# Count build of a graph network: one-hots made once per edge tile, four-node groups that address a ring slot by register, and the dense product cut in pieces of seven windows

## The edit

A tile's one-hots no longer depend on the group that uses them: VectorE makes, once per tile, a joint one-hot of source window and `dst & 3` (392 columns) and a key one-hot of 640 columns, which holds source remainder and the group's distance from the group that the tile before ended in. Both go to a ring of 8 slots of 1160 fp16 values in SBUF. The group is now four nodes (1600 groups). TensorE's first matmul of a group takes the tile already at hand, with a key column block that moves by 128 per group; then it loops over the tiles that begin in the group, with the slot's address from registers. Two groups fill one eviction, so there are 800 evictions as before. The half products of 49 windows are now pieces of 7, one after each turn but the first two of each 16; in these two a small matmul stands in as a mark. The tables of tiles per group change to steps per group and per 16 groups; an order check of the tiles is added.

```diff
-SUB = 8
-SETS = 4
-STRIDE = 1024
-TURNS = P // SUB
+SUB = 4
+PER_EVICT = 2
+TURNS = P // (SUB * PER_EVICT)
+TURNS_A_CHUNK = TURNS // 2
+CHUNK = TURNS_A_CHUNK * PER_EVICT
...
+KEYS = 5
+KEY_COLUMNS = KEYS * P
+TILE_ROW = JOINT + KEY_COLUMNS + P
+TILE_RING = 8
+QUIET_TURNS = 2
+DENSE_STEP = WINDOWS // (TURNS - QUIET_TURNS)
...
             def evict(i, h, t):
-                act.wait_ge(main_used, i * (2 * TURNS) + (h * TURNS + t + 1 + SETS))
+                act.wait_ge(counted, i * (2 * TURNS) + (h * TURNS + t + 1))
...
-            def joint_hot(to, sub, t):
-                return nc.vector.tensor_scalar(to, iota_joint, sub_start[:, bass.ds(sub, 1)], joint_of[:, bass.ds(t, 1)],
-                                               ALU.add, ALU.is_equal)
-            def extra_hots(a, sub, t):
-                turn = dve.snap(extra_turn[a], min_val=1, max_val=1 << 16)
-                dve.wait_ge(extra_used[a], turn)
-                tile_hots(src_extra[a], iota_main[:, :, 0:EXTRA], src_rem[:, bass.ds(t, EXTRA)])
-                for k in range(EXTRA):
-                    made = joint_hot(joint_extra[a][k], sub, t + k)
-                made.then_inc(extra_ready[a], 1)
-                dve.reg_add(extra_turn[a], extra_turn[a], 1)
...
+            def make_tile():
+                t = dve.snap(tile, min_val=0, max_val=TILES - 1)
+                row = (t & (TILE_RING - 1)) * TILE_ROW
+                dve.wait_ge(tile_done, t + 1)
+                nc.vector.tensor_scalar(tile_ring[:, bass.ds(row, JOINT)], iota_tile[:, 0:JOINT], joint_of[:, bass.ds(t, 1)],
+                                        None, ALU.is_equal)
+                nc.vector.tensor_scalar(tile_ring[:, bass.ds(row + JOINT, KEY_COLUMNS)], iota_tile, key_of[:, bass.ds(t, 1)],
+                                        None, ALU.is_equal).then_inc(tile_ready, 1)
+                dve.reg_add(tile, tile, 1)
+
+            def chunk_tiles(j):
+                n = dve.snap(steps_regs[j], min_val=0, max_val=TILES - 1)
+                with dve.If(n > 0):
+                    with dve.Fori(0, n):
+                        make_tile()
...
-            def joint_tile(to, sources, joint, k, first):
-                for c in range(2):
-                    m = nc.tensor.matmul(to[:, c, :], sources[:, :, k], joint[k][:, c * (JOINT // 2):(c + 1) * (JOINT // 2)],
-                                         start=first, stop=True, skip_group_check=not first)
-                return m
...
+            def tile_product(to, at, key_at, first):
+                return nc.tensor.matmul(to, tile_ring[:, bass.ds(at + key_at, P)], tile_ring[:, bass.ds(at, JOINT)],
+                                        start=first, stop=True, skip_group_check=not first)
+
+            def sub_product(to, steps):
+                pe.reg_alu(key, key, P, ALU.add)
+                pe.reg_alu(key, key, JOINT + KEY_COLUMNS, ALU.min)
+                tile_product(to, pe.snap(row, min_val=0, max_val=(TILE_RING - 1) * TILE_ROW),
+                             pe.snap(key, min_val=JOINT, max_val=JOINT + KEY_COLUMNS), True)
+                n = pe.snap(steps, min_val=0, max_val=TILES - 1)
+                with pe.If(n > 0):
+                    with pe.Fori(0, n):
+                        pe.reg_add(tile, tile, 1)
+                        t = pe.snap(tile, min_val=1, max_val=TILES - 1)
+                        at = pe.snap((t & (TILE_RING - 1)) * TILE_ROW)
+                        pe.wait_ge(tile_ready, t + 1)
+                        tile_product(to, at, JOINT, False).then_inc(tile_done, 1)
+                        pe.reg_mov(row, at)
+                        pe.reg_mov(key, JOINT)
+
+            def dense_step(i, h, part):
+                for q in range(part * DENSE_STEP, (part + 1) * DENSE_STEP):
                     d = nc.tensor.matmul(ps_dense[:, h, :], count_ring[:, h, q, :], parts[:, q, :],
                                          start=(q == 0), stop=(q == WINDOWS - 1))
-                if part == 1:
-                    d.then_inc(dense_ready, 1)
+                    if q == part * DENSE_STEP:
+                        d.then_inc(counted, 1)
+                    if q == WINDOWS - 1:
+                        d.then_inc(dense_ready, 1)
+
+            def mark(a):
+                nc.tensor.matmul(ps_mark[a], iota16[:, 0:P], iota16[:, 0:4], start=True, stop=True).then_inc(counted, 1)
...
             def build_and_first_layer():
                 at = Pass(pe, FUSED)
+                pe.wait_ge(tile_ready, 1)
                 with pe.Fori(0, PAIRS) as i:
                     for j in range(SLOTS):
-                        with pe.Fori(0, 2) as q:
-                            subs(i * (2 * P // SUB // SETS) + j * 2 + q)
-                        if j < 2:
-                            with pe.If(i > 0):
-                                dense_part(earlier(i), 1, j)
-                        else:
-                            dense_part(i, 0, j - 2)
+                        h = j // 2
+                        pe.load(steps_regs, sub_steps[0:1, bass.ds((i * SLOTS + j) * CHUNK, CHUNK)])
+                        for u in range(TURNS_A_CHUNK):
+                            turn = j % 2 * TURNS_A_CHUNK + u
+                            pe.wait_ge(sub_copied, i * (2 * TURNS) + (h * TURNS + turn + 1))
+                            for a in range(PER_EVICT):
+                                sub_product(ps_count[turn % 2][:, a, :], steps_regs[u * PER_EVICT + a])
+                            if turn < QUIET_TURNS:
+                                mark(turn % 2)
+                                continue
+                            if turn == QUIET_TURNS:
+                                pe.wait_ge(sub_copied, i * (2 * TURNS) + (h * TURNS + 2))
+                                pe.wait_ge(dense_taken, i * 2 + (h + 1))
+                                pe.sem_inc(pe_turn, 1)
+                            dense_step(i, 1 - h, turn - QUIET_TURNS)
                         with pe.If(i < at.rounds):
                             whole_block(at, i, j, ps_more_fused[j % 2])
```

More of the change, by code:

```diff
@@ L27 @@
 I32 = mybir.dt.int32
+I16 = mybir.dt.int16
 ALU = mybir.AluOpType
@@ L65 @@
 EPS = 1e-5
-assert BLOCKS % SLOTS == 0 and SUB * WINDOWS <= STRIDE and (P // SUB) % SETS == 0 and WINDOWS % GROUP == 0 and GROUPS % 2 == 0 and HEAD % 2 == 0 and P // SUB // SETS == 4
+assert BLOCKS % SLOTS == 0 and JOINT <= 512 and WINDOWS % GROUP == 0 and GROUPS % 2 == 0 and HEAD % 2 == 0
+assert DENSE_STEP * (TURNS - QUIET_TURNS) == WINDOWS and RING_WORDS + TILES <= HEAD_NODES and TILE_RING & (TILE_RING - 1) == 0
 def PROJECT(p):
@@ L103, in gnn_program @@
         sumT = sbuf("sumT", [P, SUMS])
[L104 to L110, removed]
+        tile_words = sumT[:, 0:RING_WORDS]
+        tile_ring = tile_words.bitcast(F16)
+        joint_of = sumT[:, RING_WORDS:RING_WORDS + TILES]
+        key_of = sbuf("key_of", [P, TILES])
         wide = sbuf("wide", [P, WINDOWS * 3 * D // 2])
@@ L154, in gnn_program @@
         split_low = [s[:, BLOCK_TILES * 2 * D:].rearrange("p (k n) -> p k n", n=D) for s in split]
-        range_p = cut(msg_flat, 0, 2 * BLOCKS)
-        range_p1 = cut(msg_flat, 2 * BLOCKS, 2 * BLOCKS)
+        clamped = cut(msg_flat, 0, BLOCKS)
+        lowest = cut(msg_flat, BLOCKS, BLOCKS)
+        highest = cut(msg_flat, 2 * BLOCKS, BLOCKS)
+        unordered = cut(msg_flat, 3 * BLOCKS, 1)
         stage_fn = sbuf("stage_fn", [P, 2, GROUP * P])
         stage_flat = stage_fn[:, :, :].rearrange("p h n -> p (h n)")
[L160 to L166, removed]
+        iota_tile = cut(stage_flat, 0, KEY_COLUMNS // 2).bitcast(F16)
         dst_lo = sumT[:, 0:TILES].bitcast(I32)
         dst_hi = sumT[:, TILES:2 * TILES].bitcast(I32)
[L169 to L172, removed]
+        tile_most = sumT[:, HEAD_NODES:HEAD_NODES + TILES]
+        tile_least = sumT[:, HEAD_NODES + TILES:HEAD_NODES + 2 * TILES]
+        tile_minus = sumT[:, HEAD_NODES + 2 * TILES:HEAD_NODES + 3 * TILES]
+        tile_base = dst_lo
+        sub_count = sumT[0:1, HEAD_NODES:HEAD_NODES + SUBS]
+        sub_end = sumT[0:1, HEAD_NODES + SUBS:HEAD_NODES + 2 * SUBS]
+        sub_tmp = sumT[0:1, HEAD_NODES + 2 * SUBS:HEAD_NODES + 3 * SUBS]
+        sub_first = sumT[0:1, 0:SUBS].bitcast(I32)
+        sub_last = sumT[0:1, SUBS:2 * SUBS].bitcast(I32)
         tmp = sbuf("tmp", [P, GROUP, D])
@@ L189, in gnn_program @@
         more = sbuf("more", [1, BLOCKS], I32)
-        sub_table = sbuf("sub_table", [1, 2 * (SUBS + SETS)], I32)
-        by_sets = sub_table[:, 0:2 * SUBS].rearrange("a (s two k) -> a s two k", two=2, k=SETS)
-        sub_tile, sub_more = by_sets[:, :, 0, :], by_sets[:, :, 1, :]
+        sub_steps = sbuf("sub_steps", [1, SUBS + CHUNK], I16)
+        chunk_steps = sbuf("chunk_steps", [1, CHUNKS + SLOTS], I32)
         found = sbuf("found", [P, TURNS])
@@ L222, in gnn_program @@
         ps_deg = ps[:, 0, 0:WINDOWS]
-        ps_sub = ps[0:1, 4:6, 0:P // SUB // 2 * HEAD]
```

(153 more changed lines are left out.)

107 lines of the change are left out of this document (52 added, 55 removed).

## What the kernel has to compute

```python
def _gcn_conv(x, W, b, src, dst, norm):          # three times, with relu between
    h = x @ W
    msg = h[src] * norm[:, None]                 # norm = dinv[src] * dinv[dst]
    return jax.ops.segment_sum(msg, dst, num_segments=N) + b

def _L1_gnn_ref(x, edge_basis, src, dst, ...):   # once, after the three
    hv = x @ W_pre.T + b_pre
    filt = edge_basis @ W_rad.T + b_rad
    h = jax.ops.segment_sum(hv[src] * filt, dst, num_segments=N)
    return silu(h @ W_post.T + b_post)
```

## The kernel as it stood

| | |
|---|---|
| time, median of 3 runs | 5848.98 us (5843.95 to 5850.11) |
| span of the profiled execution | 5845.3 us |
| TensorE busy | 4378.9 us (75%) |
| VectorE busy | 2819.8 us (48%) |
| ScalarE busy | 946.0 us (16%) |
| GpSimd busy | 2940.3 us (50%) |

### Profiler output for the unedited kernel

The page is one execution under the profiler, slowest core; times in us unless marked ns, Lnnn a source line. Parts: engine busy times, 40 slices in busy tenths (PEclk is TensorE's granted clock), DMA queues, the critical chain, the costliest instruction groups (busy, mean ns, idle before and its releaser), DMA issues.

```text
span 5845.3 us, 111101 instructions
## 1 busy us (share of the span) xinstructions
PE 4378.9 (75%) x31388; PEld 3515.8 (60%) x31389; DVE 2819.8 (48%) x8076; ACT 946.0 (16%) x2182; POOL 2940.3 (50%) x3031
## 2 busy tenths in 40 slices
PE   4657777888888888999689995566666666666665
PEld 3432344555555568999689995455555555555555
DVE  8978777777777764222342223422222222222225
ACT  0011233444455541000110000100000000000002
POOL 0021234455400004777547774177777777777772
PEclk9989999999999987999689996566566666666665
DMA  1000111122211113555135552022222222222221
GB/s 35 0 28 16 43 45 60 60 70 65 72 57 68 68 46 125 178 177 175 24 126 180 179 179 43 29 46 47 46 47 46 47 46 47 46 47 47 46 47 32
DMA packets 158668, 407.12 MB, mean 70 GB/s; under 512 B 67564, under 2 KB 80940, under 8 KB 139124
## 3 DMA queue, kind: packets, MB, share of 16 engines
q1 hardware_dynamic: 62068, 305.32, 14.8%
q0 software_dynamic: 96256, 98.76, 8.8%
HBM read 307.53 MB, written 96.33 MB: 69 GB/s over the span
## 4 chain that ended last, share of the span: by engine, by line
PE 36%; POOL 26%; issue 20%; DVE 11%; DVEq 5%; DMA 1%; SPq 0%; ACT 0%; POOLq 0%; ACTq 0%
POOL rows_flat L511 26%; PE ps L1281 14%; PE ps L1261 6%; PE ps L1382 5%; PE ps L1395 5%; PE ps L1253 5%; DVE sumT L986 4%; DVE hot L699 2%; DVE stage_fn L695 1%; PE ps L1239 1%; DVEq L1061 1%; DVEq L695 1%; DVE hot L1219 1%; DVEq L986 1%; DVE hot L689 0%
## 5 line engine op out<-in xcount | busy, mean ns | idle before, releaser
L511 POOL DMA_INDIRECT rows_flat<-table,row_stage x3008 | 2895.4, 963 | 1723.4 <-issue 1611.5
L1261 PE MATMUL ps<-hot,msg_flat 128*64 128x160 f32 x3136 | 810.1, 446 | 716.5 <-DVE msg_flat L807 716.5
L1261 PEld LDWEIGHTS ps<-hot,msg_flat 128*64 128x64 f32 x3136 | 651.7, 216 | 831.2 <-issue 731.0
L1382 PE MATMUL ps<-sumT,stage_fn 128*128 128x392 f16 x3976 | 859.8, 336 | 334.0 <-DVE sumT L986 193.3
L986 DVE TENSOR_SCALAR sumT<-stage_fn,sub_start,sumT 128x784 f16<-128x784 f16 x1988 | 890.9, 481 | 5.4 <-issue 4.4
L1382 PEld LDWEIGHTS ps<-sumT,stage_fn 128*128 128x128 f16 x3976 | 311.8, 98 | 861.1 <-issue 563.4
L1281 PE MATMUL ps<-wide,ring 128*128 128x192 bf16 x9800 | 826.4, 247 | 0.0
L591 ACT ACTIVATE ring<-ps 128x784 fp8e4<-128x784 f32 x800 | 657.1, 822 | 1004.9 <-PE ps L1382 976.9
L1281 PEld LDWEIGHTS ps<-wide,ring 128*128 128x128 fp8e4 x9800 | 803.8, 98 | 22.7 <-issue 22.7
L689 DVE TENSOR_SCALAR hot<-iota,dst_rel 128x160 f32<-128x160 f32 x3008 | 702.1, 304 | 227.2 <-issue 183.6
L807 DVE TENSOR_TENSOR msg_flat<-rows_flat,ps 128x512 f32<-128x512 f32 x196 | 134.7, 687 | 1009.1 <-DMA rows_flat<-table,row_stage 1008.7
(11 more groups left out here) (146 smaller groups left out, 2145.4 us busy)
## 6 DMA issues: line engine op xcount, KB each, us to landing
ring<-counts SPq DMA_DIRECT2D x100, 1568.0 KB
counts<-ring SPq DMA_DIRECT2D x50, 1568.0 KB, 6.3
rows_flat<-table,row_stage POOLq DMA_INDIRECT x3008
ring<-in_radial SPq DMA_DIRECT2D x196, 200.0 KB
table<-node SPq DMA_DIRECT2D x56, 224.0 KB, 1.9
out<-node SPq DMA_DIRECT2D x13, 224.0 KB
ring<-in_dst SPq DMA_DIRECT2D x1, 784.0 KB
ring<-in_src SPq DMA_DIRECT2D x1, 784.0 KB
```

The source lines that it names most:

```text
L511: nc.gpsimd.indirect_dma_start(out=rows[:, j, k * D:(k + 1) * D], out_offset=None, in_=table[:, :], in_offset=bass.IndirectOffsetOnAxis(ap ...
L1261: s = nc.tensor.matmul(to, of, mats[:, k, :], start=(k == 0), stop=(k == BLOCK_TILES - 1))
L1382: m = nc.tensor.matmul(to[:, c, :], sources[:, :, k], joint[k][:, c * (JOINT // 2):(c + 1) * (JOINT // 2)], start=first, stop=True, skip_g ...
```

## A guess before measuring

The prediction took no engine as full in the build: VectorE set the pace early, TensorE and ScalarE handing over PSUM buffers later. Sum: 5849 - 350 (overlap) + 100 (Ifs and loops), about 5600 us, range 5410 to 5810.

## Timing with the edit

New time over old: 1.203, so slower.

| | before | changed |
|---|---|---|
| time, median | 5846.47 us (4 runs) | 7024.77 us (4 runs, 7018.76 to 7057.13) |
| span of the profiled execution | 5845.3 us | 7025.7 us (its own time 7027.56 us) |

The ratio is 1.203, with a 95% interval of 1.200 to 1.207: 20% slower, against a forecast of 5600 us.

A forecast was written before the change was run, and what follows sets the result against it.

The forecast's parts named there:

- VectorE would save about 570 us on the one-hots: Build stage, VectorE: one-hots made once per tile cost 715 us in all instead of 1286, 570 less.
- 1258 fewer matmuls, 270 us less busy: Build stage, TensorE: 3976 count matmuls become 1600 + 1118, at 0.216 us busy each 270 us less.
- With perfect overlap a turn is 1.15 us of array work, and ScalarE is under it: Late build: some 2.7 count and seven dense matmuls per turn, 0.55 + 0.6 = 1.15 us, with ScalarE under it.
- 9.5 us for eight turns: Late build with perfect overlap: eight turns take 9.5 us, where eight turns and one dense half repeated in 12.3 us.
- the 88 halves: Dense halves of the 44 windows after the first six, two each; these windows would save about 250 us.
- ScalarE's floor of 815 us: Build stage, ScalarE: 800 evictions stay, near 1.02 us each with the accumulator read, so at least 815 us.
- I take back 100 us: TensorE's sequencer in the build: 100 us added for 1600 Ifs and 1118 loop turns with register addresses.
- the overlap of 350 us: Build stage: overlap saves about 250 us in the windows after the first six and some 100 in the early ones.
- The strongest way to the other side: Build: TensorE's instruction stream limits; 1.15 us a group, 1840 us for 1600, kernel near 5950 us; slower by over 0.2%: 0.14.
- The rest of the kernel stays as it is: Outside the build stage: no change in time expected.

The follow-up runs named there:

- with the stream thinned: Changed kernel with constant count-matmul operands, one step loop per 16 groups, and one single-register load replacing the 16-register load: 5670.98 us.

## Review

### Why the prediction was wrong

The main cause of the 20% is shown: **TensorE's instruction stream, not its array, sets the pace of the changed build**. Cutting every count matmul from 392 to 64 columns moved the time by 36 us of 7028 (the wrong way), while taking away register addressing, per-group Ifs and register loads around the same matmuls gave 5671 us, 1357 less. In the stage that builds the counts the stream holds 16,877 control records for 6565; they and the gaps between them fill 2911 us, all of the stage, with 46 us in gaps over 0.2 us, where the kernel before had 592 us in such gaps. That is 1180 us more than the stage took before (1734 us), and the whole loss of the kernel.

Point by point:

- *VectorE would save about 570 us on the one-hots.* It saved 481: the one-hots took 805 us for 1286 (0.72 us a tile, not 0.64). Right in kind, and worth nothing, since VectorE then waited 1799 us for TensorE.
- *1258 fewer matmuls, 270 us less busy.* The number was exact, 2718. Their busy time rose from 860 to 1124 us instead, as they ran alone and for much of the stage at a lower clock (0.73 granted, 0.98 before).
- *With perfect overlap a turn is 1.15 us of array work, and ScalarE is under it.* The turn (8 nodes, one eviction) took 1.49 us without a step (a pass of the loop over the edge tiles that begin in a group) and 2.37 with one. With constant matmul operands and no register addressing it was 1.25 us with one such step: the figure for the array was near, the overlap was not to be had. Eight times 1.15 is 9.2, where the forecast used 9.5 us for eight turns, a slip of some 26 us over the 88 halves. ScalarE's floor of 815 us was too high: with the stream thinned, evictions followed each other every 0.91 us, not 1.02.
- *The part that failed: "I take back 100 us" for 1600 Ifs and 1118 loop passes with register addresses on TensorE's stream, and with it the overlap of 350 us that they were set against.* No row of the forecast priced them. Measured, a group of four nodes without a step takes the stream 0.71 to 0.84 us, a first step 0.80 us and each further one 0.96, some 2160 us for all 1600 groups, more than the whole stage before; nothing of the overlap was gained, and the stage grew by 1180 us. Yet the kernel before had records to price them from: its branch at L1427, its load of four registers at L1414, and 59 ns by the median between two control records.

```profile
L1427 PEldq COMPARE_BRANCH  x992: 65/202/312, 401.8 to 2120.9; - x199
```

```profile
L1414 PEldq TENSOR_LOAD <-sub_table x200: 327/332/343, 457.1 to 2120.5; - x100
```

- In the changed kernel a group without a step has a taken branch of 0.21 us and three register records of 175, 37 and 29 ns: 0.45 us, and 0.71 with the gaps between them. Two such groups make some 1.5 us a turn, more than the forecast's 1.15 us of array work. So nothing could be saved on TensorE, and the steps and loads make it a loss.
- *The strongest way to the other side* in the forecast was this mechanism, TensorE's stream as the limit, at 1.15 us a group and 5950 us. Measured is (800 x 1.54 + 922 x 0.80 + 196 x 0.96) / 1600 = 1.35 us a group, and on top of it two costs that were not in the forecast: the 100 loads of 16 int16 registers, 454 us, of which keeping the table as int32 gave back 306 (the kernel then took 6755 us, 272 less), and 24 backward branches of the long loop body, 122 us. So the mechanism was named, with a chance of 0.14, and undersized.
- *The rest of the kernel stays as it is.* It did: 3711 us from the last dense matmul's start before, 3689 after.
- The cut of the dense product in pieces of seven was taken as part of the overlap and not priced alone. It is what worked: with the dense product back in halves of 49 matmuls, the changed kernel takes 7471 us, 446 more.

The Trainium skill's page "Perfetto Trace Analysis", section "Sequencer Loop", says that a sequencer pushes an engine instruction into a queue but executes a control instruction itself. The traces agree: matmuls went on queued while the stream ran ahead (three in 0.66 us with constant operands), and stood 0.5 to 1.0 us apart in the changed kernel, where four to seven control records lay between them. The same page, in "Identifying the Most-Contended Engine", has the engine of highest occupancy as the one to optimize, and warns that matmul busy time is a poor measure for TensorE. In this stage the busy shares were 63% for TensorE, 31% for its weight loads, 30% for VectorE and 25% for ScalarE; none of them near full, and by none of these rows is the limiting part seen.

What stays open: why the outer loop's backward branch took 5.7 us; the price of an If by itself, which is read from records and gaps (about 520 us in the stream for some 1500 Ifs) and not from a run that took away nothing else; and the stage starts some 25 us later than before, which was not looked into. Constant operands took away the register arithmetic and the addresses from registers together, so the two are not told apart by a time.

### What to carry to other kernels

Before matmuls are traded for register addresses, loops and Ifs, add up the control records per matmul from the stream of the same engine, with the gaps between them (here 59 ns each), and set the sum against the array's time; a saving in the array counts only while the stream stays ahead. Where the stream limited, independent queued work, here a piece of seven matmuls of another product, rode nearly free between the control records; such work should be cut in small pieces and spread. Register tables are best loaded rarely and in the type that loads fast, here int32.

### What the runs showed of the hardware

- A load of 16 int16 values into TensorE's registers took 3.80 us, of 16 int32 values 1.11 us, of 4 int32 values 0.33 us, of one int32 value 0.31 us.
- Between two control records of TensorE's stream lay 59 ns by the median, in the kernel before and in the changed one; over 16,877 records the gaps made 1149 us, beside 1762 us in the records.
- The backward branch of the outer loop took 0.21 us with the shorter bodies of three of the experiments and 5.7 us (median, up to 7.1) with the changed kernel's. That the length of the body does it is the likely reading; it was not varied alone.
- The branch of an If is recorded with 0.21 us by the median where it was taken (678 times) and with 0.07 where it fell through (922 times).
- The granted clock was lower where the array was busy for less of the stage, and the time didn't follow the clock: 0.54 with count matmuls of 64 columns (array busy 54%) and 0.73 with 392 (63%), in stretches of 2940 and 2892 us.
